# Second attention: three of a pair's 26 source columns chosen by TensorE, from bf16 distance rows spread by DMA

**Trace summary.** One profiled execution on the slowest core, in us unless ns is written; L12 is line 12 of the kernel. 1 busy time (PEld: TensorE's weight loads), 2 busy tenths in 40 slices (PEclk: granted clock), 3 DMA queues, 4 the chain that ended last, 5 costly groups with the idle time before them and its releaser, 6 DMA issues. The chain is left out here.

```text
span 3015.1 us, 43439 instructions
## 1 busy us (share of the span) xinstructions
PE 1847.1 (61%) x12988; PEld 1499.8 (50%) x12988; DVE 2063.6 (68%) x4698; ACT 1380.5 (46%) x3308; POOL 1670.3 (55%) x1762
## 2 busy tenths in 40 slices
PE   1677876666666775356579665555555555550895
PEld 0466765555555664254434345555555555550343
DVE  2378797779879994569940467777777777776204
ACT  1334354444444552135500257777777777770102
POOL 0477777777777775200012267777777777764121
PEclk7789987888888886688989887777777777775897
DMA  3655566666666664102356134444444444432651
GB/s 90 201 187 179 182 208 197 205 205 191 215 195 202 211 217 123 42 1 110 129 196 234 50 79 119 118 119 118 119 119 118 119 119 118 119 112 60 228 199 52
DMA packets 198181, 437.59 MB, mean 145 GB/s; under 512 B 52730, under 2 KB 98952, under 8 KB 197912
## 3 DMA queue, kind: packets, MB, share of 16 engines
q1 hardware_dynamic: 118274, 260.92, 23.6%
q0 software_dynamic: 68992, 168.64, 21.4%
q10 hardware_dynamic: 10774, 6.13, 0.8%
HBM read 272.91 MB, written 162.63 MB: 144 GB/s over the span
## 5 line engine op out<-in xcount | busy, mean ns | idle before, releaser
L718 POOL DMA_INDIRECT zone<-kv_d,T_ends x830 | 788.5, 950 | 358.1 <-issue 248.9
L757 POOL DMA_INDIRECT zone<-h_d,zone x744 | 704.9, 947 | 226.7 <-issue 219.4
L1428 PE MATMUL ps<-zone 128*128 128x132 f32 x3150 | 509.5, 338 | 436.9 <-ACT zone L996 436.9
L1428 PEld LDWEIGHTS ps<-zone 128*128 128x128 f32 x3150 | 497.5, 249 | 449.0 <-ACT zone L996 444.7
L969 ACT ACTIVATE zone<-zone,minus_node 128x128 f32<-128x128 f32 x1600 | 475.8, 387 | 0.0
L1128 PE MATMUL ps<-R,zone 128*128 x1664 | 340.7, 361 | 68.1 <-DVE zone L1744 58.4
L1405 PE MATMUL ps<-zone 128*128 128x512 bf16 (+1 forms) x1500 | 307.3, 366 | 89.7 <-DVE zone L2067 89.7
L1128 PEld LDWEIGHTS ps<-R,zone 128*128 128x128 f32 x1664 | 291.1, 241 | 93.5 <-issue 77.7
L744 POOL DMA_INDIRECT sums_d<-hb,sum_to_i x40 | 38.8, 971 | 489.1 <-ACT hb L954 479.9
L1218 PE MATMUL ps<-zone 128*128 128x136 f32 x1664 | 251.0, 300 | 42.3 <-issue 29.1
L1405 PEld LDWEIGHTS ps<-zone 128*128 128x128 bf16 x1500 | 141.9, 99 | 249.2 <-DVE zone L2067 90.2
(11 more groups left out here) (482 smaller groups left out, 3012.6 us busy)
## 6 DMA issues: line engine op xcount, KB each, us to landing
zone<-adj_d SPq DMA_DIRECT2D x18, 3200.0 KB, 11.2
parts_d<-zone SPq DMA_DIRECT2D x104, 544.0 KB
state_att<-zone SPq DMA_DIRECT2D x62, 884.0 KB, 4.0
zone<-labels_d SPq DMA_DIRECT2D x52, 512.0 KB, 5.8
adj_d<-zone SPq DMA_DIRECT2D x46, 400.0 KB, 2.4
zone<-kv_d,T_ends POOLq DMA_INDIRECT x830
zone<-h_d,zone POOLq DMA_INDIRECT x744
adj_d<-X SPq DMA_DIRECT2D x14, 400.0 KB
```

The source lines that it names most:

```text
L718: nc.gpsimd.indirect_dma_start(out=ring_slots[:, h % RING, at, :], out_offset=None, in_=kv_d, in_offset=bass.IndirectOffsetOnAxis(ap=edge_ ...
L757: nc.gpsimd.indirect_dma_start(out=gathered[b][:, j * w:(j + 1) * w], out_offset=None, in_=table, in_offset=bass.IndirectOffsetOnAxis(ap=i ...
L1428: mm = nc.tensor.matmul(chosen_in[b], chosen_by[b][:, t, :], H_rows[:, t, 0:D + H2], start=(t == 0), stop=(t == NT - 1))
```

**Old kernel.**

| | before |
|---|---|
| median of three runs | 3018.94 us |
| profiled execution's own time, span | 3017.04 us, 3015.1 us |
| busy over the span: VectorE, TensorE, GpSimd, ScalarE | 68%, 61%, 55%, 46% |
| second attention's loop, stretch 2200 to 2400 us: GpSimd, VectorE, ScalarE, TensorE busy | 151.25, 151.77, 146.52, 106.61 us |
| in the same stretch: granted TensorE clock, DMA share, GB/s | 0.74, 0.41, 117 |
| a load of 3200 KB from `adj_d` (18 of them), issue to landing | 11.2 us |
| indirect DMAs from `h_d`: number, first and last start | 744, 1772.3 and 2702.6 us |

**Computes.**

```python
h = typed_linear(x, ntype, W_typed).reshape(n, 4, 32)
h_l = typed_linear(h_flat, ..., al_w).reshape(n, 4, 32).sum(-1)   # h_r alike
e = leaky_relu(h_l[src] + h_r[dst], 0.2)
m = segment_max(e, dst); ex = exp(e - m[dst])
alpha = ex / segment_sum(ex, dst)[dst]
agg = segment_sum(h[src] * alpha, dst)
out = relu(agg... + x @ W_res + b_res)
```

**Patch.** Step 0 of a pair now has two columns chosen by TensorE (11 and 12), step 1 has one (12). So a pair has 23 indirect DMAs and three choices. The squares are no longer taken tile by tile with a bias of its own: during `gcn_sum(0)` VectorE computes, for all 96 chosen columns, the source's distance from each tile's first node as bf16, SyncE keeps these rows (3200 bf16 each) in DRAM, and one DMA of ScalarE's queue spreads such a row of 6400 bytes to all 128 partitions. One Square over 3200 values with the partition's number as bias takes the place of 25. In the typed stage the first three choices are prepared at single tiles (8, 13, 18 and 10, 15, 20) where each tile had two squares. Some small tiles of the end of the attention move into `gathered[0]`'s space.

```diff
-    GATHERED = J - 1
+    CHOSEN = ((0, J - 2), (0, J - 1), (1, J - 1))
+    GATHERED = (J - 2, J - 1)
+    CHOSEN_ROWS = (ESTEPS + 2) // 2 * len(CHOSEN)
...
+                if k == 0:
+                    sp.wait_ge(LS["rows_kept"], 16)
+                    sp.dma_start(chosen_src, src_rows_d).then_inc(LS["rows_back"], 16)
...
+                    if k == 0 and n == 1:
+                        sp.wait_ge(LS["from_tile"], 1)
+                        flat = view(from_tile, "q t e -> q (t e)")
+                        sp.dma_start(from_tiles_d[0:CHOSEN_ROWS, :], flat).then_inc(LS["from_tiles_kept"], 16)
...
-                        for j in range(GATHERED):
+                        for j in range(GATHERED[b]):
...
-            def row_of(step, b):
-                nc.scalar.dma_start(src_row[b], view(src_rows_d[bass.ds(step, 1), :], "o e -> (o e)").partition_broadcast(128)).then_inc(S[f"row{b}"], 16)
-            def apart_from(t, b):
-                return nc.scalar.activation(chosen_by[b][:, t, :], src_row[b], ACT.Square, bias=minus_node[:, t:t + 1])
+            def row_of(pair, q):
+                nc.scalar.dma_start(from_tiles[q % 2], view(from_tiles_d[bass.ds(pair * len(CHOSEN) + q, 1), :], "o e -> (o e)").partition_broadcast(128)).then_inc(S[f"row{q % 2}"], 16)
+            def apart_from(q, use):
+                act.wait_ge(S[f"row{q % 2}"], 16 * ((2 * use + q // 2 if q % 2 == 0 else use) + 1))
+                nc.scalar.activation(view(chosen_by[q], "p t e -> p (t e)"), from_tiles[q % 2], ACT.Square, bias=minus_id1[:, 0:1]).then_inc(S["apart"], 1)
+            def chosen(q, use):
+                act.wait_ge(S["apart"], use * len(CHOSEN) + q + 1)
+                row_of(*((use, 2), (use + 1, 1), (use + 1, 0))[q])
+                flat = view(chosen_by[q], "p t e -> p (t e)")
+                nc.scalar.activation(flat, flat, ACT.Relu, bias=ones[:, 0:1], scale=-1.0).then_inc(S["chosen"], 1)
...
-                for b in range(2):
-                    act.wait_ge(S[f"row{b}"], 16)
-                    last = apart_from(t, b)
...
+                if t in (8, 13, 18):
+                    apart_from((t - 8) // 5, 0)
+                if t in (10, 15, 20):
+                    chosen((t - 10) // 5, 0)
...
-            for b in range(2):
-                chosen(b, b, 0)
...
-                    choose(it * 2 + b + 2, b, it + 1)
+                    for q, (step, _) in enumerate(CHOSEN):
+                        if step == b:
+                            choose(q, it + 1)
                     put(1 - b, it + b)
...
-            def choose(b, use):
-                pe.wait_ge(LS["chosen"], use * 2 + b + 1)
+            def choose(q, use):
+                step, col = CHOSEN[q]
+                pe.wait_ge(LS["chosen"], use * len(CHOSEN) + q + 1)
                 for t in range(NT):
...
-                mm.then_inc(LS["product"], 1)
+                if col == J - 1:
+                    mm.then_inc(LS["product"], 1)
...
+                    done(v.tensor_scalar(tile_starts, minus_node[:, :], part_id[:, 0:1], 1.0, ALU.add, ALU.add))
+                    dve.wait_ge(LS["rows_back"], 16)
+                    v.tensor_tensor(from_tile, bc(chosen_src.unsqueeze(1), [CHOSEN_ROWS, NT, 128]),
+                                    bc(tile_starts[0:CHOSEN_ROWS, :].unsqueeze(2), [CHOSEN_ROWS, NT, 128]), ALU.add).then_inc(LS["from_tile"], 1)
...
-                    dve.wait_ge(S[f"landed{b}"], (it + 1) * (16 * GATHERED))
+                    dve.wait_ge(S[f"landed{b}"], (it + 1) * (16 * GATHERED[b]))
```

More of the change, by code:

```diff
@@ L84, in gnn_kernel @@
     EHALF = ESTEPS // 2
-    GATHERED = J - 1
+    CHOSEN = ((0, J - 2), (0, J - 1), (1, J - 1))
+    GATHERED = (J - 2, J - 1)
+    CHOSEN_ROWS = (ESTEPS + 2) // 2 * len(CHOSEN)
+    assert CHOSEN_ROWS <= 128
     EL = ESTEPS * J
@@ L172, in gnn_kernel @@
         adj_d = dram("adj_d", [PIECES, 128, NT * PCOLS], BF16)
-        src_rows_d = dram("src_rows_d", [ESTEPS + 6, 128])
+        src_rows_d = dram("src_rows_d", [CHOSEN_ROWS, 128])
+        from_tiles_d = dram("from_tiles_d", [CHOSEN_ROWS + len(CHOSEN), NT * 128], BF16)
         sums_d = [dram(f"sums{k}_d", [PAD + PAIR * SBLK * 128, D]) for k in range(2)]
@@ L270, in gnn_kernel @@
         dst_lanes_f = part.take([EL + 2])
-        src_cols = part.take([ESTEPS + 2])
-        src_rows = part.take([128])[0:ESTEPS + 2, :]
+        src_cols = part.take([CHOSEN_ROWS])
+        src_rows = part.take([128])[0:CHOSEN_ROWS, :]
         label_out = labels[0][:, 0:SB * 128].rearrange("p (c e) -> p c e", e=128)
@@ L354, in gnn_kernel @@
         expd, scaled = ps[3][:, 0:2 * J * H2], ps[4][:, 0:D + H2]
-        mT, MT, MprevT = (part.take([128])[0:H2, :] for k in range(3))
         MM, md, me = (part.take([2 * H2]) for k in range(3))
         Es, Gs = (part.take([D + H2]) for k in range(2))
-        EsT, GsT, CT, CTx = (part.take([256]) for k in range(4))
[L359 to L365, removed]
+        carry_row = part.take([W2_])
+        from_tiles = [part.take([NT * 128], BF16) for b in range(2)]
+        chosen_by = [part.take([NT, 128]) for q in CHOSEN]
+        H_rows = part.take([NT, HXW])
+        chosen_in = (ps[1][:, 0:D + H2], ps[1][:, D + H2:2 * (D + H2)], ps[2][:, 0:D + H2])
+        part = Zone(gathered[0][:, 0:GATHERED[0] * (D + H2)])
+        mT, MT, MprevT = (part.take([128])[0:H2, :] for k in range(3))
+        EsT, GsT, CT, CTx = (part.take([256]) for k in range(4))
+        part = Zone(zone, ZONE - 2000)
+        chosen_src = part.take([128])[0:CHOSEN_ROWS, :]
+        tile_starts = part.take([NT])
+        from_tile = part.take([NT, 128], BF16)[0:CHOSEN_ROWS]
         src_lanes = sb("src_lanes", [128, (ESTEPS + 2) * J], I32)
@@ L597, in _ @@
             sp.wait_ge(PV.sem, PV["cont read"])
-            sp.dma_start(src_rows_d[0:ESTEPS + 2, :], src_rows).then_inc(LS["rows_kept"], 16)
-            sp.dma_start(src_rows_d[ESTEPS + 2:, :], src_rows[0:4, :]).then_inc(LS["rows_kept"], 16)
+            sp.dma_start(src_rows_d, src_rows).then_inc(LS["rows_kept"], 16)
             sp.wait_ge(consts_ready, 1)
@@ L665, in sum_stores @@
                     load(n + 2)
+                    if k == 0 and n == 1:
+                        sp.wait_ge(LS["from_tile"], 1)
+                        flat = view(from_tile, "q t e -> q (t e)")
+                        sp.dma_start(from_tiles_d[0:CHOSEN_ROWS, :], flat).then_inc(LS["from_tiles_kept"], 16)
+                        sp.dma_start(from_tiles_d[CHOSEN_ROWS:, :], flat[0:len(CHOSEN), :]).then_inc(LS["from_tiles_kept"], 16)
                 for b in range(2):
@@ L961, in _ @@
             S, H = LS, H2
-            def row_of(step, b):
-                nc.scalar.dma_start(src_row[b], view(src_rows_d[bass.ds(step, 1), :], "o e -> (o e)").partition_broadcast(128)).then_inc(S[f"row{b}"], 16)
-            def apart_from(t, b):
-                return nc.scalar.activation(chosen_by[b][:, t, :], src_row[b], ACT.Square, bias=minus_node[:, t:t + 1])
-            act.wait_ge(LS["rows_kept"], 32)
+            def row_of(pair, q):
[8 more added lines that the diff above has]
+                nc.scalar.activation(flat, flat, ACT.Relu, bias=ones[:, 0:1], scale=-1.0).then_inc(S["chosen"], 1)
+            act.wait_ge(LS["from_tiles_kept"], 32)
             act.wait_ge(*event("V:x x1"))
-            for b in range(2):
-                row_of(b, b)
+            for q in range(2):
+                row_of(0, q)
             for b in range(2):
@@ L980, in residual @@
                 nc.scalar.copy(R[:, t, :], product_in[b][2][:, 0:D]).then_inc(TS["typed"]["second"], 1)
-                for b in range(2):
-                    act.wait_ge(S[f"row{b}"], 16)
-                    last = apart_from(t, b)
-                    if t == NT - 1:
-                        last.then_inc(S["apart"], 1)
+                if t in (8, 13, 18):
+                    apart_from((t - 8) // 5, 0)
+                if t in (10, 15, 20):
+                    chosen((t - 10) // 5, 0)
             def normed_x1(t):
@@ L990, in _ @@
             turned_tiles(TS["typed"], residual, normed_x1)
[L992 to L1003, removed]
+            def choose(q, use):
+                apart_from(q, use)
+                chosen(q, use)
             def put(b, use):
@@ L1007, in put @@
                 act.wait_ge(S[f"free{b}"], use + 1)
-                nc.scalar.copy(gathered[b][:, GATHERED * (D + H2):], chosen_in[b]).then_inc(S["put"], 1)
-            for b in range(2):
-                chosen(b, b, 0)
+                fetched = (ps[1][:, 0:2 * (D + H2)], chosen_in[2])[b]
+                nc.scalar.copy(gathered[b][:, GATHERED[b] * (D + H2):], fetched).then_inc(S["put"], 1)
             put(0, 0)
@@ L1015, in pair @@
                 for b in range(2):
-                    act.wait_ge(S[f"landed{b}"], (it + 1) * (16 * GATHERED))
+                    act.wait_ge(S[f"landed{b}"], (it + 1) * (16 * GATHERED[b]))
```

(32 more changed lines are left out.)

**Outcome.** Run time went down by 0.82%.

The changed kernel takes 2994.49 us (median of four runs, 2992.1 to 2996.75) against 3018.26 us before, where a fourth run has joined the three. The ratio is 0.9918, 95% interval 0.9906 to 0.993: 23.8 us less. The profiled execution took 2995.1 us, its span is 2993.5 us.

The account below looks back on a forecast made before the run. The prediction took GpSimd's issue of indirect DMAs to set the loop's pace, 28.7 us a pair after the change. Sum: 3018.9 - 38.7 for the loop + 5 for the typed stage = 2985 us, range 2974 to 3002.

Parts of the forecast that it names:

- The typed stage: Before the loop: six ScalarE blocks of 3 us hold up ScalarE's copies, 0.5 to 1.5 us each, about 5 us added.
- About 28.4 us, just below 28.7: In the loop: a pair's chain through VectorE and ScalarE takes about 28.4 us and fits under GpSimd's issue of 28.7.
- the loop's term: In the loop: one of a pair's 24 indirect DMAs less, 1.249 x 31 = 38.7 us saved.
- the large term: In the loop: the 38.7 us saved by GpSimd issuing one indirect DMA fewer per pair.
- The way to slower: In the loop: large spreads crowd DMA engines, rows and gathers land late, pair 31.0 us, about 3055 us; slower 0.07.
- 8.6 us for the spreads: In the loop: spreads move 3 x 0.82 MB per pair, 8.6 us, beside a DMA share of 0.41, under 0.75 in all.
- The squares: ScalarE in the loop: 25 squares of 7.4 us become one estimated at the Relu's 2.96 us; six such are 17.8 us.
- the 24.3 predicted: TensorE in the loop: a pair's three products take 3 x 8.1 = 24.3 us and fit.

**Why the prediction was right, and where its sum was off.**

**The main cause of the 23.8 us.** GpSimd's issue of indirect DMAs set the loop's pace at 1.249 us each, and the change takes one of 24 per pair away. The prediction put this at 38.7 us over 31 pairs; from the first to the last indirect DMA the trace shows 38.0 us less (930.3 to 892.3). With one unused indirect DMA put back per pair and all else of the change kept, that stretch was 930.7 us again, and the kernel took 3029.2 us, 11.3 us more than before the change. So neither ScalarE's lighter work nor the third product made the gain.

**The typed stage was under-priced.** The prediction allowed 0.5 to 1.5 us for each of six blocks of 3 us on ScalarE, 5 us in all. The stage grew from 47.3 to 57.1 us, 1.6 us a block, and the first indirect DMA started 8.8 us later. ScalarE's squares and Relus had as much work in the stage as the squares before (17.8 us against 17.3), but in six pieces of 3 us where two squares of 0.39 us had stood at each tile. Behind each piece the next tile's norm came late: TensorE waited for ScalarE six times, 11.5 us in all, and VectorE's waits for TensorE grew from 5.6 to 15.6 us. With the six blocks moved behind the stage it took 47.3 us again, and the kernel 2980.98 us, 13.5 us less; some 4 us of these were gained ahead of the stage, where nothing was changed, and their cause is open.

**"About 28.4 us, just below 28.7" was the step that failed.** These are the times of a pair of steps, by the chain through ScalarE and by GpSimd's issue. The prediction saw the closest chain: VectorE's step 0 starts, ScalarE's exponent, two Squares and two Relus, the copy, then VectorE's step 1. It summed 15.3 us for the first part, and the trace shows 15.3 to 15.4. For the other it took 13.0 us of step and a start of about 0.1; the trace shows 13.5, since VectorE stands still for 0.60 us at the turn of the pair before it opens the next step. Before the change this idle time lay inside the wait for the landing and cost nothing. So the chain takes 28.85 us a pair. GpSimd went on issuing at its own 28.73, and VectorE's steps fell behind it by some 0.1 us a pair: the lag from a step's last indirect DMA to the step's opening grew from 6.9 us at the second step to 10.0 at the last, 3.1 us. The other part is what a chain without slack can't give back: the old loop too opened its second step late, 4.6 us after the issue, but came down to 2.7 us; this one kept its 6.9, which is 4.2 us more. Together 7.3 us. Why the second step's rows landed 2.3 us later than before is not shown. With ScalarE's copy of step 1's product moved between its two pairs of Square and Relu, the lag at the end was 3.1 us and the kernel took 2988.4 us. With one more indirect DMA left out the kernel took 2993.5 us, where GpSimd's pace would have given 2956: GpSimd was no longer what held the loop.

**The sum.** 3018.3 - 38.0 + 8.8 + 7.3 + 0.4 = 2996.8 us; the median is 2994.5. The differences are those of the two profiled executions, of which the one before lay 1.2 us under its median and the one after 0.6 us above. The prediction was 2985 us, 2974 to 3002, a gain of 34 us where 23.8 were measured. It lacked 3.8 us of the typed stage's 8.8, all of the 7.3, 0.7 us of the loop's term and the 0.4 behind it. All four misses point the same way, so the range did not hold because errors cancelled; it held because the large term was right and the range wide enough for the rest.

**The way to slower.** Crowded DMA queues were named as the strongest. The DMA share in the loop rose from 0.41 to 0.63, under the 0.75 predicted. (Its 8.6 us for the spreads mixes units: three of 800 KB, at 3200 KB in 11.2 us, are 8.4.) Landings do come later at times: with the extra indirect DMA put in, the last one landed about 3 us later than before the change, and with ScalarE's copy moved up, steps opened up to 6.2 us after their last issue where it had been at most 3.1 in the steady loop. But such delays didn't add up pair by pair, and those two loops, which have slack, regained them.

**The squares.** One Square of 3200 bf16 values was estimated at the Relu's 2.96 us and took 2.95; 25 of 128 values took 7.4 (each lasts 387 ns, but they start 296 ns apart and overlap). The Trainium skill, "ScalarE: Activation LUTs", section "What ACT_TABLE_LOAD costs", gives an activation with a per-partition bias as 280 ns plus 0.833 ns per value, for float32 and bf16 alike. An estimate by that rule is 2946 and 387 ns; the traces show 2948 and 387 and agree.

**What to carry to other kernels.**

When the pacing engine gets lighter by a few per cent, write down the next cycle with its waits as well as its busy times, to a tenth of a microsecond, and look for idle time that is hidden today inside a wait: here 0.60 us at the loop's turn decided which cycle held. A loop whose limiting cycle has no slack also keeps the delay of its start, here 4.2 us. And a copy that another engine waits for should not stand behind work for the next round; moved up, it gained 6.1 us. Many short instructions made one long one save time on their own engine in the loop (2.95 for 7.4 us), but the engines that wait behind the long one can lose more: here 9.8 us in the typed stage.

**What the runs showed of the hardware that was not expected.**

TensorE's granted clock in the loop rose with its work. In the stretch 2200 to 2400 us it was busy for 106.6 us at a clock of 0.74 before and for 136.9 us at 0.85 after; a matmul of the choices took 297 ns on the mean where it had taken 337. The three products took 19.6 us a pair (204.1 us in 300 us of 28.85 us pairs) and not the 24.3 predicted from the 8.1 us that one took at the lower clock. The two rows of the windows view, before and after, each from its own trace (busy us and count of TensorE, its weight loads, VectorE, ScalarE and GpSimd; then clock, DMA share, GB/s):

```profile
2200.00:2400.00 200.00, 106.61 (x670) 103.88 (x668) 151.77 (x509) 146.52 (x394) 151.25 (x161) 0.74 0.41 117
```

```profile
2200.00:2400.00 200.00, 136.85 (x1038) 134.12 (x1037) 157.09 (x527) 129.93 (x84) 151.16 (x161) 0.85 0.63 204
```

GpSimd's pace of issue didn't move though the core's DMA traffic rose from 117 to 204 GB/s: 944 ns and a gap of 0.30 us in both.
